# An expert stage written anew: unrolled tiles, another order of the steps, expert numbers read for eight tiles at once

### Which function is being tuned?

```python
def _swiglu(h):
    x_glu, x_lin = jnp.split(h, 2, axis=-1)
    x_glu = jnp.minimum(x_glu, LIMIT)               # LIMIT = 7.0
    x_lin = jnp.clip(x_lin, -LIMIT, LIMIT)
    return x_glu * jax.nn.sigmoid(ALPHA * x_glu) * (x_lin + 1.0)   # ALPHA = 1.702
...
vals, idx = jax.lax.top_k(g, K)                     # g: gate, 16 experts, K = 4
w = jax.nn.softmax(vals, axis=-1) / K
full_w = jnp.zeros((T, E), jnp.float32).at[jnp.arange(T)[:, None], idx].set(w)
h = jnp.einsum('th,ehf->tef', t, w1) + b1           # 192 -> 384
h = _swiglu(h)
y = jnp.einsum('tei,eih->teh', h, w2) + b2          # 192 -> 192
out = jnp.einsum('teh,te->th', y, full_w) * K
return x + out.astype(x.dtype).reshape(Bx, Sx, Hx)
```

### What does the change do?

The expert stage is unrolled over all 144 tiles, and the work is put in another order on each engine, with more turns between a tile's steps. The clamp of the gated half is folded into two other operations (a minimum with the limit in the product, and a minimum with the sigmoid at the limit). Twelve of the sixteen experts are prepared before the first tile, and up to six raw weight matrices are on their way. The row ring has six places. The scatters of the last four token tiles, sixteen of them, are issued at the head of the expert stage. The last stage is joined to the expert stage, its buffers lying where the weights were. The matmul with the low half waits for it inside the chain. TensorE reads eight expert numbers at once, in every eighth tile.

```diff
+LATE = 4
+STAGED = 6
+EARLY = 12
+RING = 6
+SIG_MOST = 1 / (1 + math.exp(-ALPHA * LIMIT))
...
 local attention, GpSimd:
                 def send_row(n, j):
-                    if not here(n):
+                    if not 0 <= n < NT - LATE:
...
-                for c in range(NT + 11):
+                for c in range(NT + 9):
...
 experts, SyncE:
+                for n in range(RAW, E - 2):
+                    load_raw(n)
                 sp.wait_ge(s_base, 1)
+                sr.wait_landed(sp)
...
+                    if RING <= k < RING + 2:
+                        load_raw(E - 2 + k - RING)
...
 experts, TensorE:
-                def load_experts(i):
-
+                def load_experts(k):
+
+                    if not here(k) or k % 8:
+                        return
                     _, values = nc.values_load_multi_w_load_instructions(
-                        own[0:1, bass.ds(i.n, 8)], engines=[mybir.EngineType.PE], min_val=0, max_val=E - 1,
+                        own[0:1, k:k + 8], engines=[mybir.EngineType.PE], min_val=0, max_val=E - 1,
...
                     for d, value in enumerate(values):
-                        expert[i.c - 4 + d] = value
+                        expert[k + d] = value
...
+                def chain(dst, high, low, low_done, weights):
+
+                    nc.tensor.matmul(dst, high[:, 0:128], weights(0, 128), start=True, stop=False)
+                    nc.tensor.matmul(dst, high[:, 0:128], weights(3, 128), start=False, stop=False)
+                    nc.tensor.matmul(dst, high[:, 128:256], weights(1, 128), start=False, stop=False)
+                    pe.wait_ge(*low_done)
+                    nc.tensor.matmul(dst, low[:, 0:128], weights(0, 128), start=False, stop=False)
+                    return nc.tensor.matmul(dst, low[0:66, 128:256], weights(2, 66), start=False, stop=True)
...
-                def body(i):
-                    if i.c % 4 == 0 and (i.r is not None or i.c < NTILE):
-                        load_experts(i)
-                    transpose_x(i + 1)
-                    first(i)
-                    transpose_a(i - 2)
-                    second(i - 3)
-                pe.wait_ge(s_bw, 16)
-                march(pe, body, E, 1, 3)
...
+                for c in range(NTILE + 6):
+                    transpose_a(c - 5)
+                    first(c - 2)
+                    load_experts(c - 1)
+                    transpose_x(c)
+                    second(c - 6)
...
 experts, ScalarE:
+                for n in range(EARLY):
                     round_w(n)
-                march(act, body, E, 1, 3)
+                for c in range(NTILE + 7):
+                    if 0 <= c < 2 or 4 <= c < 6:
+                        round_w(EARLY + (c if c < 2 else c - 2))
+                    sigmoid(c - 4)
+                    high_x(c - 1)
+                    weigh(c - 7)
+                    high_a(c - 5)
...
 experts, VectorE:
-                    nc.vector.tensor_scalar(glu[:, k.par, :], psF[k.par][:, 0:I], LIMIT, None, ALU.min)\
-                      .then_inc(s_glu, 1)
...
+                    nc.vector.scalar_tensor_tensor(out=part[:, k % 2, :], in0=psF[k % 2][:, 0:I], scalar=LIMIT,
+                                                   in1=lin[:, k % 2, :], op0=ALU.min, op1=ALU.mult).then_inc(s_part, 1)
...
+                for c in range(NTILE + 6):
+                    if 0 <= c < 2 or 4 <= c < 6:
+                        low_w(EARLY + (c if c < 2 else c - 2))
+                    clamp(c - 3)
+                    low_a(c - 6)
+                    times_glu(c - 3)
+                    times_sigmoid(c - 4)
+                    low_x(c - 1)
...
 experts, GpSimd:
+                for n in range(NT - LATE, NT):
+                    for j in range(TOPK):
+                        sr.send(n, j)
```

More of the change, by code:

```diff
@@ L1 @@
+import math
 import concourse.bass as bass
@@ L712, in local_attention @@
         wqkv, wo, tscale, gw, kr, coef = lw.wqkv, lw.wo, lw.tscale, lw.gw, lw.kr, lw.coef
+        row, sloti, s_sc = sr.row, sr.sloti, sr.scattered
         idle = sb("l_idle", [128, 3])
@@ L1432, in _, with __init__, send, wait_landed @@
                     keep_h(c - 8)
-                for n in range(KEEP):
-                    pool.wait_ge(s_sc[n], 16 * TOPK * ((NT - n + KEEP - 1) // KEEP))
+class SlotRows:
+    def __init__(self, nc, e, c, slots):
+        self.nc, self.slots = nc, slots
+        self.row = c.enter_context(nc.sbuf_tensor("l_row", [128, KEEP, TOPK, ROW], F32))
+        self.sloti = c.enter_context(nc.sbuf_tensor("l_sloti", [128, NT, TOPK], I32))
+        self.scattered = [e.enter_context(nc.semaphore(f"l_rows_scattered{n}")) for n in range(KEEP)]
+    def send(self, n, j):
+        self.nc.gpsimd.indirect_dma_start(self.slots[:, :], bass.IndirectOffsetOnAxis(self.sloti[:, n, j:j + 1], 0),
+                                          self.row[:, n % KEEP, j, :], None).then_inc(self.scattered[n % KEEP], 16)
+    def wait_landed(self, engine):
+        for n in range(KEEP):
+            engine.wait_ge(self.scattered[n], 16 * TOPK * ((NT - n + KEEP - 1) // KEEP))
 class ExpertInputs:
@@ L1448, in __init__ @@
         self.loaded = c.enter_context(nc.semaphore("e_inputs"))
-        self.raw_in = [c.enter_context(nc.semaphore(f"e_w_raw_in{n}")) for n in range(RAW)]
+        self.biased = c.enter_context(nc.semaphore("e_biases_kept"))
+        self.raw_in = [c.enter_context(nc.semaphore(f"e_w_raw_in{n}")) for n in range(STAGED)]
         self.loads = ((self.upto[:, :], a["upto"]), (self.threshold[:, :], a["threshold"]),
@@ L1452, in __init__, with load, staged, nth_staged @@
         self.count = 16 * len(self.loads)
-    def load(self, sp, n):
-        sp.dma_start(self.raw[:, n % RAW, :, :], self.a["w12"][n]).then_inc(self.raw_in[n % RAW], 16)
-def experts(nc, cum, slots, places, biases, ident, ew):
+    def load(self, sp, n, place):
+        sp.dma_start(place, self.a["w12"][n]).then_inc(self.raw_in[staged(n)], 16)
+def staged(n):
+    return n % STAGED if n < E - 2 else n - (E - 2)
+def nth_staged(n):
+    return 1 + sum(staged(m) == staged(n) for m in range(n))
+def experts(nc, hall, cum, slots, sr, places, biases, ident, ew, out):
+    CT = 4
+    NC = NT // CT
+    HALF = CT // 2
     with ExitStack() as c:
@@ L1464, in experts @@
         sem = lambda n: c.enter_context(nc.semaphore(n))
+        x = sb("e_row", [128, RING, WIDE])
+        xh = sb("e_x_high", [128, 2, 256], F32R)
+        lin = sb("e_lin", [128, 2, I])
+        part = sb("e_part", [128, 2, I])
+        sig = sb("e_sig", [128, 2, I])
+        act_ = sb("e_act", [128, 2, 256])
+        ah = sb("e_act_high", [128, 2, 256], F32R)
+        y = sb("e_y", [128, 4, D])
+        target = sb("e_target", [128, NTILE], I32)
+        weight = sb("e_weight", [128, NTILE])
+        rest = KEEP * TOPK * ROW + NT * TOPK - RING * WIDE - 6 * 256 - 6 * I - 4 * D - 2 * NTILE
+        sb("e_rest_of_slot_rows", [128, rest])
         w = sb("e_w", [128, E, 4, WCOLS], F32R)
+        xl = sb("e_x_low", [128, 2, 256], F32R)
+        al = sb("e_act_low", [128, 2, 256], F32R)
         ones = sb("e_ones", [128, 2])
+        dull = sb("e_first_sigmoid", [1, 1])
         above = sb("e_above", [E, NT])
@@ L1473, in experts @@
         base = sb("e_first_slot", [1, NTILE], I32)
[L1474 to L1486, removed]
+        own = sb("e_expert", [1, NTILE], I32)
         psX = [ps(f"e_psX{n}", [128, 512]) for n in range(2)]
@@ L1503, in experts @@
         s_wl = sem("e_w_low_done")
-        s_in = [sem(f"e_row_in{n}") for n in range(4)]
+        s_in = [sem(f"e_row_or_part_in{n}") for n in range(NC)]
         s_x = sem("e_x_transposed")
@@ L1519, in experts, with raw @@
         s_sent = [sem(f"e_y_sent{n}") for n in range(4)]
+        s_mm = sem("c_total_mm")
+        s_sum = sem("c_sum_done")
+        s_ha = sem("c_hall_by_act")
+        s_end = sem("c_written")
+        later = w[:, E - 2:E, :, :].rearrange("p e m n -> p (e m n)").bitcast(F32)
+        later = later.rearrange("p (s m n) -> p s m n", m=2, n=WCOLS)
+        def raw(n):
+            return ew.raw[:, staged(n), :, :] if staged(n) < RAW else later[:, staged(n) - RAW, :, :]
+        here = lambda n: 0 <= n < NTILE
+        chunk = lambda n: slice(n * CT, (n + 1) * CT)
+        part_in = lambda n: 16 + 32 * (NTILE // RING if n < RING else 0)
+        cols = lambda n, m: slice((n * CT + m * HALF) * D, (n * CT + (m + 1) * HALF) * D)
         with nc.Block() as block:
@@ L1524, in _, with load_raw @@
             def _(sp):
+                def load_raw(n):
+                    free = max((m for m in range(n) if staged(m) == staged(n)), default=-1)
+                    wait(sp, s_wl, 2 * (free + 1))
+                    ew.load(sp, n, raw(n))
+                for n in range(RAW, E - 2):
+                    load_raw(n)
                 sp.wait_ge(s_base, 1)
+                sr.wait_landed(sp)
                 first_slot = []
@@ L1533, in _ @@
```

(140 more changed lines are left out.)

235 lines of the change are left out of this document (72 added, 163 removed).

### What does the profiler show before the change?

One profiled execution on the slowest core, in us unless ns is written; L12 is line 12 of the kernel. 1 busy time (PEld: TensorE's weight loads), 2 busy tenths in 40 slices (PEclk: granted clock), 3 DMA queues, 4 the chain that ended last, 5 costly groups with the idle time before them and its releaser, 6 DMA issues. The chain is left out here.

```text
span 1330.5 us, 34209 instructions
## 1 busy us (share of the span) xinstructions
PE 1164.8 (88%) x9432; PEld 957.0 (72%) x9433; DVE 1025.8 (77%) x3146; ACT 822.4 (62%) x2605; POOL 681.6 (51%) x996
## 2 busy tenths in 40 slices
PE   5999999999999959999999985277888888888857
PEld 4787877877878748888888874266666666667644
DVE  4888888888888825899999883377888888787844
ACT  3777777777777637888888862355555555555521
POOL 4556555555565532588888888112333333333330
PEclk8999999999999979999999985557999999999979
DMA  6333334334334425666666651353222232332339
GB/s 219 151 145 153 155 146 172 141 141 178 146 142 166 139 63 144 151 161 171 166 173 164 173 141 57 115 160 120 84 84 84 84 85 85 87 85 84 84 113 394
DMA packets 182476, 183.10 MB, mean 138 GB/s; under 512 B 83909, under 2 KB 162327, under 8 KB 177096
## 3 DMA queue, kind: packets, MB, share of 16 engines
q1 hardware_dynamic: 168968, 154.33, 37.1%
q0 software_dynamic: 13376, 27.17, 5.8%
HBM read 73.06 MB, written 108.37 MB: 136 GB/s over the span
## 5 line engine op out<-in xcount | busy, mean ns | idle before, releaser
L1788 POOL DMA_INDIRECT expert_out<-e_y,e_target x144 | 146.8, 1020 | 295.3 <-ACT e_weight L1644 225.4
L684 POOL TENSOR_SCALAR p_p<-p_p,p_inv 128x256 f32<-128x256 f32 x384 | 194.6, 528 | 2.0
L471 ACT ACTIVATE p_p<-p_psS,p_negmax 128x256 f32<-128x256 f32 x384 | 176.8, 474 | 7.8 <-DVE p_negmax L570 7.7
L1581 PE MATMUL e_psF<-e_w,e_x_high 128*128 x432 | 144.1, 389 | 37.7 <-DVE e_x_low L1728 25.2
L1651 ACT ACTIVATE e_sig<-e_glu 128x192 f32<-128x192 f32 x144 | 52.4, 364 | 193.3 <-DVE e_glu L1736 193.3
L1419 POOL DMA_INDIRECT slot_rows<-l_row,l_sloti x128 | 144.4, 1128 | 31.6 <-issue 29.9
L570 DVE TENSOR_REDUCE p_negmax<-p_psS 128x2 f32<-128x512 f32 x192 | 122.9, 681 | 25.1 <-PE p_psS L376 25.0
L1581 PEld LDWEIGHTS e_psF<-e_w,e_x_high 128*128 128x128 f32 x432 | 76.2, 200 | 65.2 <-issue 65.0
L1581 PE MATMUL e_psY<-e_w,e_act_high 128*128 x432 | 105.8, 316 | 12.9 <-issue 6.3
L682 POOL TENSOR_TENSOR p_idle<-p_inv 128x1 f32<-128x1 f32 x64 | 12.5, 195 | 199.2 <-DVE p_inv L578 199.2
L392 PE MATMUL p_psT<-ident,p_p 128*128 128x128 f32 x768 | 109.4, 279 | 1.8 <-ACT p_pT L492 1.7
(11 more groups left out here) (181 smaller groups left out, 3510.1 us busy)
## 6 DMA issues: line engine op xcount, KB each, us to landing
slot_rows<-p_blank SPq DMA_DIRECT2D x33, 1568.0 KB, 5.7
rel_scratch<-l_sq SPq DMA_DIRECT2D x64, 384.0 KB
e_row<-slot_rows SPq DMA_DIRECT2D x144, 96.0 KB, 1.9
l_bias<-rel_scratch SPq DMA_DIRECT2D x128, 96.0 KB
c_part<-expert_out SPq DMA_DIRECT2D x8, 1536.0 KB, 17.2
e_w_raw<-in_w SPq DMA_DIRECT2D x16, 576.0 KB, 3.7
p_x<-in_xT SPq DMA_DIRECT2D x32, 256.0 KB, 2.7
p_x<-in_xT SPq DMA_DIRECT2D x64, 128.0 KB, 2.9
```

Of the source, the lines that this page charges most:

```text
L471: last = nc.scalar.activation(p[:, b, j, :], psS[u][:, g, :], ACT.Exp, bias=negmax[:, b, j:j + 1], scale=1.0, accum_out=total[:, b, j:j + 1])
L684: last = nc.gpsimd.tensor_scalar(p[:, b, j, :], p[:, b, j, :], inv[:, b, j:j + 1], 1.0, ALU.mult, ALU.mult)
L1581: last = nc.tensor.matmul(dst, lhsT, weights(m, k), start=q == 0, stop=q == len(parts) - 1)
L1788: nc.gpsimd.indirect_dma_start(places[:, :], bass.IndirectOffsetOnAxis(target[:, k.n:k.n + 1], 0), y[:, k.ring, :], None).then_inc(s_sent[ ...
```

### What were the times without the change?

| what | value |
|---|---|
| time, median of 3 runs | 1332.29 us (1332.26 to 1333.44) |
| the profiled execution | 1332.25 us, span 1330.5 us |
| TensorE (PE) busy | 1164.8 us, 88% |
| VectorE (DVE) busy | 1025.8 us, 77% |
| ScalarE (ACT) busy | 822.4 us, 62% |
| GpSimd (POOL) busy | 681.6 us, 51% |
| last matmul of local attention / first of the experts | 822.49 / 842.15 us |
| first row transpose / last matmul of the experts | 848.15 / 1282.17 us |
| loads of the last stage issued | 1289.58 us |

### What happened to the run time?

The kernel now needs 10.6% less time.

The changed kernel takes 1191.99 us (median of 4 runs, 1188.7 to 1193.2) against 1332.51 us beside it: a ratio of 0.894, 95% interval 0.8921 to 0.896.

The account below looks back on a forecast made before the run. The prediction took TensorE to pace the expert stage. It summed 63 us from the tile pace and 25 from the ramp, less 3 for fill, drain and the joined stage, to 85 us saved: 1247 us, range 1225 to 1275.

Parts of the forecast that it names:

- the pace of a tile: Expert stage, 144 tiles: from 2.74 to 2.30 us a tile, saving 63 us.
- What paced the loop before: Expert stage, steady part: TensorE paces it, busy 84 of 100 us, 2.74 us a tile.
- The floor of 2.18 us: TensorE's own streaming in the expert stage: about 2.18 us a tile, taken from its two fast steps.
- The read of the numbers: Expert numbers read by TensorE: 0.98 us of idle time per read, over eight tiles 0.12 us a tile.
- Unrolling: Expert loops: counted with fewer reads, earlier chain starts, less VectorE work and more slack as leaving only TensorE's streaming.
- One operation less on VectorE: Expert tiles: one of nine VectorE operations goes, among the changes that together leave TensorE's streaming as the pace.
- Ramp, fill and drain: Expert stage: ramp of about 40 us cut to 15, saving 25; deeper pipeline costs some 5 us to fill and drain.
- The joined last stage: End of the kernel: joining the last stage to the expert stage saves 2 us.
- the rest, which was to stay at 41 us: End of the kernel: the last 41 us, bound by DMA, stay.
- The first tile: Start of the expert stage: weight preparation lies beside the sixteen moved scatters, so it starts at about the same moment.
- The rival: TensorE's queue sets the pace: unrolled code at 2.95 us a tile, ending near 1340 us; chance of slower 0.04.

### Why was the prediction wrong: it took TensorE for the engine that paced the loop?

The direction was right; the gain was 140 us where 85 were forecast, and the step that failed is the first, on which the largest term was built: the pace of a tile was to fall from 2.74 to 2.30 us and save 63 us; it fell to 1.86 us and saved 127.

**What paced the loop before.** The prediction said that TensorE did, from its busy time of 84 of 100 us and from tile starts 3.81, 2.15 and 2.21 us apart. The main cause of the measured gain is another: the old order held VectorE and ScalarE in a ring. VectorE's clamp of the first product released ScalarE's sigmoid, the rounding of an earlier tile stood behind that sigmoid in ScalarE's queue, and VectorE waited for the rounding, 0.50 us a tile (50.8 us in 102 tiles). With its 2.20 us of work that makes 2.70 of the 2.74 us, and VectorE waited for almost nothing else; its tiles came 2.6 to 2.8 us apart, evenly, while TensorE's starts jumped about. With the old turns put back into the unrolled kernel it took 1295.46 us, 2.61 us a tile, with a wait of 0.67 us at that point; with ScalarE's two steps exchanged and nothing else, 1227.39 us. One exchange in a queue that was busy half of the time is worth 68 us. So of the 140 us about half, 68, come with the ring opened, 35 with the other differences of order, and 37 had come with the old turns already. In the unrolled kernel with the old turns the product and not the clamp releases the sigmoid, and in the original kernel, with its loop, the exchange was not tried; there the ring is read from the trace.

**The floor of 2.18 us.** The prediction took the two short steps of TensorE for its own streaming. Measured, its streaming is 1.86 us a tile, ten tiles without a gap in 18.6 us. A turn's four steps before were 2.81, 3.81, 2.15 and 2.21 us; the first, and the second without its gap of 0.98 us, are as long as VectorE's, which the prediction did not ask about. The short steps held waits as well. Their windows before (length, busy time of matmuls, weight loads, VectorE, ScalarE and GpSimd, clock, DMA share, GB/s) show weight loads for 1.87 and 1.86 us:

```profile
1136.38:1138.53 2.15, 2.14 (x14) 1.87 (x15) 1.96 (x9) 1.00 (x5) 0.96 (x1) 1.00 0.21 61
1138.53:1140.74 2.21, 2.13 (x16) 1.86 (x15) 1.57 (x7) 1.40 (x6) 0.50 (x2) 1.00 0.39 105
```

Over 1100 to 1200 us before, the weight loads were busy for 69.08 us per 36.5 tiles, 1.89 us each, within 2% of the pace that was reached. The Trainium skill, page "Perfetto Trace Analysis", section "Identifying the Most-Contended Engine", says that the busy share of matmuls is no good measure of how near TensorE is to its limit, because pipelined matmuls look smaller in the trace, and names the busy share of the weight loads as one to use instead. The traces here agree: 69% before, with a third of the time to be won, and 98% after. By these shares VectorE, at 80%, was the busiest engine before, and it had idle time too, so no engine was full.

**The read of the numbers.** The prediction charged 0.12 us a tile for it, after the 0.98 us gap at the head of each loop turn. With twice as many reads the changed kernel took 1191.55 us, so in the new code a read is free, and "eight at once, in every eighth tile" is worth nothing over every fourth. Its place is worth much: moved ahead of the second transposes, in unrolled code, and done in every fourth tile, the read costs 1.2 us each time (1233.38 us). By the trace of the kernel before, the gap cost nothing there either, since VectorE's steps did not grow over it.

**Unrolling.** The prediction counted it among what lets the gaps go. In a loop of four tiles with the new order and the read at the head of the turn the kernel took 1271.76 us, but without the read in that loop 1190.37 us, and with the read in the middle of a turn 1200.59 us (in these two, tiles of the loop use the numbers of an earlier read). So the loop itself, with its register waits, costs nothing that can be measured, and a loop whose read stands elsewhere is 9 us behind the unrolled code, not 80.

**One operation less on VectorE.** Put back, it costs 21 us (1212.98 us), and VectorE is busy for 99.94 of 100 us; without it VectorE, at 97 of 100 us, stays just under TensorE's 1.86 us.

**The sum.** The pace was to save 144 x 0.44 = 63 us; it saved 144 x (2.74 - 1.86) = 127. Ramp, fill and drain were 434.0 - 395 = 39 us before and 280.6 - 268 = 13 after: 26 saved, where 25 less 5 were forecast; how much of it comes from the weights prepared ahead and how much from the full clock from 885 us on is not shown. The joined last stage was to save 2 us and saved nothing: its loads come 5.4 instead of 7.4 us after the last matmul, but the rest, which was to stay at 41 us, takes 43.0, and the stretch from the last matmul to the end is 48.4 us after 48.3. The first tile was to start at the same moment and starts 9.7 us later, although local attention ended 6.6 us earlier: the sixteen scatters took 24 us by themselves, ahead of every row load. The weights alone would have held the first product up too, since 14 experts and not 12 were rounded ahead of the first tile, until 854.3 us; its input is rounded at 858.4 us, so by the order of the queues the scatters account for some 4 us at most (an estimate from these two times, not tried). Of the 6.6 us, 4.6 are there when the first attention stage ends (the next stage's first GpSimd instruction comes at 475.39 instead of 479.99 us), 3.3 of them behind its last normalisation, where the write of the biases was waited for before; the prediction had no term for it. 127 + 26 - 10 = 143 us, what the two spans differ by.

**The rival.** Unrolled code at 2.95 us a tile did not come: TensorE's queue, with addresses from registers, fed it without a gap.

### What carries over to other kernels?

When no engine of a pipelined loop is full, look in the timeline for the wait that comes back in every tile, and follow it round: an operation queued behind another one that waits for the first engine is a ring, and one exchange in a half-idle queue can open it. Here the engine with uneven steps followed, and the one with even steps was in the ring that set the pace. Take the busy time of the weight loads and not the fastest steps for TensorE's floor (here 1.89 against 1.86 us measured), and where registers are read for addresses, try the place of the read before its number.

### What did the runs show of the hardware that was not expected?

A read of eight numbers into TensorE's registers is free in unrolled code between the first product and the row transposes (1191.55 us with twice the reads), costs 1.2 us ahead of the second transposes in unrolled code (1233.38 us), and leaves a gap of 1.73 us at the same place when that is the head of a loop's turn (1271.76 us). What makes the difference stays open.

With that gap of 1.73 us of idle TensorE in every turn, the granted clock fell in about every second turn, to 0.84 over one turn of 10.99 us, with its first product's first matmul at 0.68 us instead of 0.44; with gaps of 0.93 us in every fourth tile (the kernel of 1233.38 us) the clock stayed at 1.00 from 900 to 1100 us. A part of such a turn ran at 1.2 instead of 2.4 GHz. As an estimate, the loop lost a quarter of its 80 us by this: 15 turns x (10.99 - 9.54) us = 22 us.

VectorE took 2.20 us of busy time for nine operations of a tile before, and 1.99 us for nine in the new order. A step from one operation to the next shows where a part of it lies: behind the product, VectorE started the next operation after 0.37 us before, where that reads the product's result, and after 0.26 us in the new order, where it reads an earlier tile's. Busy time that holds waits between dependent operations is no floor.
